# Graph network on one core: VectorE's register loads in the second layer, in pieces of four

### Which function is being tuned?

```python
h_src = (X @ W_src.T).reshape(n, H, D)
h_dst = (X @ W_dst.T).reshape(n, H, D)
e = _leaky_relu(e_src[src] + e_dst[dst])
a = _edge_softmax(e, dst, n)
m = a[:, :, None] * h_src[src]
h_neigh = jax.ops.segment_sum(m, dst, num_segments=n)
h_edge = (X_edge @ W_edge.T).reshape(-1, H, D)
e_edge = jnp.einsum('ehd,hd->eh', h_edge, attn_edge)
e2 = _leaky_relu(e_edge + e_dst[dst])
a2 = _edge_softmax(e2, dst, n)
h_edge_agg = jax.ops.segment_sum(a2[:, :, None] * h_edge, dst, num_segments=n)
h = h_dst + h_neigh + h_edge_agg
```

### What was edited?

In the second layer VectorE no longer loads all 32 registers at the top of the ring. It loads the first four `lasts` there, the other `lasts` four at a time behind the messages of slots 2, 6 and 10, for the slots that follow two later, and the `firsts` four at a time behind the messages of slots 0, 4, 8 and 12, ahead of the `add_sums` that uses the first of them. The order of the computing instructions in a slot is the same, and so is the first layer. A piece whose slots all lie outside the loop's valid range is left out.

```diff
--- before.py
+++ after.py
@@ -947,9 +947,14 @@
                         end()
 
                     def step_dve(i, valid):
-                        lasts = registers(mybir.EngineType.DVE, last_rel, i * RING - LAG_JOIN + PAD, RING, GE - 1)
-                        if layer == 1:
-                            firsts = registers(mybir.EngineType.DVE, group_first, i * RING - LAG_JOIN + PAD, RING, n_nodes)
+                        lasts, firsts = {}, {}
+
+                        def load(to, table, at, n, top):
+                            if at < RING and any(valid(k - LAG_JOIN) for k in range(at, at + n)):
+                                got = registers(mybir.EngineType.DVE, table, i * RING + at - LAG_JOIN + PAD, n, top)
+                                to.update(zip(range(at, at + n), got))
+
+                        load(lasts, last_rel, 0, RING if layer == 0 else GT, GE - 1)
                         for k in range(RING):
                             if layer == 0 and valid(k - 1):
                                 edge_logits(i, k - 1)
@@ -964,6 +969,10 @@
                                 end_total(i, k // BLK - 1)
                             if valid(k - LAG_MSG):
                                 messages(i, k - LAG_MSG)
+                            if layer == 1 and k % GT == 0:
+                                load(firsts, group_first, k, GT, n_nodes)
+                            if layer == 1 and k % GT == 2:
+                                load(lasts, last_rel, k + 2, GT, GE - 1)
                             if layer == 0 and of_block == [1]:
                                 take_max(i, k // BLK - 1)
                                 end_max(i, k // BLK - 1)
```

### What did one profiled run look like?

One profiled execution on the slowest core, in us unless ns is written; L12 is line 12 of the kernel. 1 busy time (PEld: TensorE's weight loads), 2 busy tenths in 40 slices (PEclk: granted clock), 3 DMA queues, 4 the chain that ended last, 5 costly groups with the idle time before them and its releaser, 6 DMA issues. The chain is left out here.

```text
span 5176.8 us, 102748 instructions
## 1 busy us (share of the span) xinstructions
PE 3452.6 (67%) x23782; PEld 3026.1 (58%) x23783; DVE 3330.3 (64%) x9454; ACT 1940.8 (37%) x4313; POOL 3297.1 (64%) x3357
## 2 busy tenths in 40 slices
PE   0856666666666666665006687878787887878786
PEld 0346556665555655655003577777777777777775
DVE  5556666666666666665874376767667676767676
ACT  0523333333333333333215244444444444444443
POOL 0077777777777777770530677777777777777771
PEclk9977888878888888885559698989898988989898
DMA  5666665556666666553004645544454545444444
GB/s 128 215 174 167 169 169 167 165 168 168 168 167 169 167 168 168 166 159 78 27 2 104 111 115 112 114 110 115 111 115 110 116 108 117 110 113 111 113 113 116
DMA packets 898714, 681.19 MB, mean 132 GB/s; under 512 B 440125, under 2 KB 742322, under 8 KB 898355
## 3 DMA queue, kind: packets, MB, share of 16 engines
q1 hardware_dynamic: 765547, 349.89, 27.0%
q0 software_dynamic: 133120, 330.78, 24.5%
HBM read 628.32 MB, written 51.80 MB: 131 GB/s over the span
## 5 line engine op out<-in xcount | busy, mean ns | idle before, releaser
L588 POOL DMA_INDIRECT ARENA<-hs_table,ARENA x1664 | 1589.3, 955 | 805.5 <-issue 476.4
L588 POOL DMA_INDIRECT ARENA<-qv_table,ARENA x1664 | 1577.8, 948 | 747.0 <-issue 487.2
L672 PE MATMUL banks<-ARENA 128*128 128x128 f32 x9984 | 1535.0, 312 | 446.8 <-ACT SUM L733 362.6
L672 PEld LDWEIGHTS banks<-ARENA 128*128 128x128 f32 x9984 | 1397.4, 221 | 524.2 <-issue 523.5
L829 DVE TENSOR_TENSOR ARENA<-ARENA,banks 128x512 f32<-128x512 f32 (+1 forms) x832 | 784.7, 943 | 2.1 <-PE banks L647 0.3
L705 ACT ACTIVATE ARENA<-banks 128x512 f32<-128x512 f32 (+1 forms) x832 | 498.8, 599 | 685.5 <-PE banks L609 582.5
L798 DVE TENSOR_TENSOR ARENA<-ARENA,banks 128x512 f32<-128x512 f32 x416 | 285.7, 687 | 714.2 <-DMA ARENA<-qv_table,ARENA 583.2
L625 PE MATMUL banks<-ARENA 128*128 128x132 f32 x3328 | 672.5, 337 | 0.0
L733 ACT COPY SUM<-banks 128x512 f32 x416 | 244.0, 587 | 1044.9 <-DVE ARENA L842 1040.6
L618 PEld LDWEIGHTS banks<-ARENA 128*128 128x128 f32 x3328 | 576.6, 246 | 56.4 <-issue 23.1
L618 PE MATMUL banks<-ARENA 128*128 128x128 f32 x3328 | 572.3, 329 | 16.2 <-DVE ARENA L798 9.2
(11 more groups left out here) (169 smaller groups left out, 3579.3 us busy)
## 6 DMA issues: line engine op xcount, KB each, us to landing
ARENA<-ks_table SPq DMA_DIRECT2D x1664, 64.0 KB
ARENA<-in_xe_T SPq DMA_DIRECT2D x416, 256.0 KB
ARENA<-qv_table,ARENA POOLq DMA_INDIRECT x1664
ARENA<-flag_table SPq DMA_DIRECT2D x416, 64.0 KB
ARENA<-hs_table,ARENA POOLq DMA_INDIRECT x1664
ARENA<-ed_table SPq DMA_DIRECT2D x1664, 3.0 KB
qv_table<-ARENA SPq DMA_DIRECT2D x100, 128.0 KB
ks_table<-ARENA SPq DMA_DIRECT2D x100, 128.0 KB
```

The source lines that it names most:

```text
L588: pool.indirect_dma_start(out=ring[k][:, j * width:j * width + row], out_offset=None, in_=table, in_offset=bass.IndirectOffsetOnAxis(ap=in ...
L672: last = nc.tensor.matmul(at, tile(msg[r % 2], j * S + s), tile(onehot[r % 2], j), start=j == 0, stop=j == GT - 1, skip_group_check=True)
```

### How fast was the old version?

| what | value |
|---|---|
| time, median of 3 (lowest, highest) | 5178.54 us (5178.19, 5180.72) |
| the profiled execution: its time, its span | 5178.55 us, 5176.8 us |
| busy in the whole span: PE, DVE, ACT, POOL | 3452.6, 3330.3, 1940.8, 3297.1 us |
| busy from 2900 to 4950 us (the second edge pass): PE, DVE, ACT, POOL | 1656.63, 1433.43, 912.50, 1478.96 us of 2050 |
| granted TensorE clock from 2900 to 4950 us | 0.89 |
| one messages multiply of the second layer on DVE (L829, 128x1024) | 1.21 us |
| one gather on POOL (L588), and the idle time ahead of it | 0.95 us and 0.30 us |

### Faster or slower?

Change in run time: -2.3%.

The changed kernel takes 5058.98 us (median of 4, 5057.51 to 5059.43) against 5178.36 us for the kernel before in the same session: a ratio of 0.9768, 95% interval 0.9751 to 0.9785, or 119.4 us less. The profiled execution has a span of 5055.7 us, and its mean granted TensorE clock is 0.839 against 0.828.

A forecast was written before the change was run, and what follows sets the result against it. VectorE paces the first half of each eight-slot block, TensorE the rest, with GpSimd's gathers as floor. Gain of 134 us less 39 us exposed loads gives 95 us less: 5083 us, range 5038 to 5135 us.

The forecast's parts named there:

- the stall at the turn of the ring: Second layer, turn of the sixteen-slot ring: all engines wait for VectorE, idle 7.08 us while its queue loads 32 registers.
- gross gain: Second layer without the stall: 3.1 us plus 2.0 us saved, 5.1 us a ring, 134 us over 26 rings.
- the second term: Half after the turn, reduce to long reciprocal: 20.09 against 18.08 us, 2.0 us more; TensorE starts late, at lower clock.
- The pieces: Loads four at a time, some 0.9 us each, mostly hidden behind the messages multiply; 1.5 us a ring exposed, 39 us.
- The evidence that the forecast gave: For loads hiding behind computing: TensorE loads 16 registers every four slots and stands idle at most 0.6 us for it.
- at most 0.22 us: Price of each of the 32 register loads in VectorE's queue at the turn, during 7.08 us idle.
- a floor of 80 us under the ring: GpSimd, second layer: 64 gathers of 1.25 us make 80 us of an 85.4 us ring; at most about 143 us gain.
- 26 turns in full: Second layer: the saving of 5.1 us a ring was counted over 26 rings, 134 us.
- The strongest way to the other side: Loads don't hide: three exposed 0.9 us pieces a block, 140 against 134 us gained; time near 5195 us; slower 0.07.
- a fixed cost: Some unsized cost in each piece of loads, added to the 140 us in the case ending near 5195 us.

### Why the change gained 119 us, and where the forecast of 95 us was off

**The main cause: the stall at the turn of the ring.** In the kernel before, VectorE's queue loaded 32 registers between the last slot of a ring of sixteen slots and the first of the next, two loads of 3.61 us, and VectorE stood idle for 7.08 us. ScalarE waits there for VectorE and TensorE for ScalarE, so the stall was everyone's:

```profile
3885.43 0.59 ACT L733 COPY ARENA<-banks 128x512 f32<-128x512 f32 x1 [5.61 <-DVE ARENA L842]
3887.27 0.58 PE L609 MATMUL banks<-ARENA,NODE 128*128 128x512 bf16 x1 [4.46 <-ACT ARENA L723]
```

The forecast said so, and it holds. With three of four gathers in the second layer, which takes GpSimd out of the way, a ring took 85.32 us with the loads at the top, 78.99 us with the loads in pieces, and 78.51 us with no loads at all. So the pieces save 6.3 us a ring, and the loads at the top cost between that and 6.8 us. The real kernel gets 4.9 us of it, 85.33 to 80.40 us. From the first reduce of the pass to the last that comes to 120.1 us, of the 121.1 us by which the two profiled executions differ.

**The forecast's gross gain, 5.1 us a ring: too small, by an error in the comparison.** It subtracted the half of the ring after the turn (41.13 us) from the half with the turn in it (44.27 us), 3.1 us, and then added 2.0 us because the half after the turn starts slowly. But the half used as the undisturbed one contained that slow start. Without it it is 41.1 - 2.0 = 39.1 us, and the two savings are 5.1 and 2.0 us, 7.1 us a ring; 6.3 to 6.8 us were measured. The mechanism of the second term is confirmed: from the reduce to the reciprocal the half after the turn took 20.07 us before and takes 18.05 us now, as the other half always did.

**The slow start is TensorE's clock, and less its late start.** Behind the stall of the kernel before, TensorE comes back from 4.46 us of idle time at a granted clock of 0.50, the lower of its two levels (1.2 and 2.4 GHz), and gets 1.00 again only at about 3892 us (stretch, length, busy us of PE, PEld, DVE, ACT, POOL, then the granted clock, the DMA share and GB/s):

```profile
3884.00:3885.00 1.00, 0.00 (x0) 0.00 (x0) 0.11 (x1) 0.00 (x0) 0.76 (x1) 1.00 0.83 268
3888.00:3889.00 1.00, 1.00 (x6) 0.86 (x6) 0.97 (x2) 0.96 (x2) 0.92 (x1) 0.50 0.32 73
3892.00:3893.00 1.00, 1.00 (x11) 1.00 (x10) 0.00 (x0) 0.00 (x0) 0.69 (x2) 0.98 0.50 74
```

The last matmuls of the slot that this L609 opens, and VectorE's `join_nodes` that waits for them; then the same in the undisturbed half of the same kernel, with its L609:

```profile
3890.68 2.66 PE L672 MATMUL banks<-ARENA 128*128 128x128 f32 x16
3893.38 0.17 DVE L840 TENSOR_TENSOR banks<-ARENA,banks 128x2 f32<-128x2 f32 x1 [1.81 <-PE banks L672]
```
```profile
3842.50 0.38 PE L609 MATMUL banks<-ARENA,NODE 128*128 128x512 bf16 x1
3844.29 2.00 PE L672 MATMUL banks<-ARENA 128*128 128x128 f32 x16
3847.25 0.15 DVE L840 TENSOR_TENSOR banks<-ARENA,banks 128x2 f32<-128x2 f32 x1
```

From L609 to the end of L672 TensorE needs 6.07 us at the turn (3887.27 to 3893.34 us) and 3.79 us in the undisturbed half, 2.3 us more at the lower clock. It also starts 0.5 us later against the reduce (0.62 us ahead of it instead of 1.12). Of these 2.8 us the undisturbed half has 0.96 us to spare ahead of L840, and the rest is the wait of 1.8 us. It stands in each of the 22 rings looked at, at 1.80 to 1.86 us, and never in the other half. With 0.18 us of a wait for ScalarE behind it, it is the 2.0 us. So by these rows the clock is the larger part, 2.3 of 2.8 us. In the changed kernel TensorE is busy around the turn, for 8.47 of the 8.5 us that end 0.7 us ahead of the reduce, and the clock stays at 1.00:

```profile
3823.90:3832.40 8.50, 8.47 (x77) 7.79 (x76) 4.52 (x10) 4.58 (x10) 6.57 (x7) 1.00 0.54 121
3832.40:3841.20 8.80, 7.74 (x69) 6.98 (x69) 7.97 (x24) 4.92 (x11) 6.67 (x8) 1.00 0.65 148
```

Before, TensorE was busy for 4.09 us of the first stretch, and the mean clock of the second was 0.72. The Trainium skill, page TensorE: Matmul & The Clock Gate, section "What's actually happening", says that the throttled state is the default and that activity releases it. By that rule a stall costs again after it has ended, and the trace agrees: 69 matmul records in 8.8 us at clock 1.00 against 52 at 0.72.

**The pieces: 1.5 us a ring were forecast, 0.5 us or less measured.** VectorE's queue works on while VectorE computes. With the pieces behind the messages multiply of 1.21 us, the load of 0.97 us runs inside it, and the next instruction is late by 0.15 us where a load of firsts stands between them, not at all behind the lasts. With the same pieces just ahead of the messages each left VectorE idle for some 1.0 us, and the kernel took 5121.5 us, 63 us more than the changed one: half of the gain hangs on what the loads stand behind. The Trainium skill, page Perfetto Trace Analysis, section "Sequencer Loop", says that the sequencer reads an instruction and, if it is one for the engine, pushes it into a queue, and that a control instruction it executes itself. By that rule a load overlaps only with engine work that was issued before it, as both runs show. The evidence that the forecast gave was weaker than it looked: TensorE's load of sixteen registers takes 1.1 us there, not the 3.6 us of VectorE's, so its idle time of 0.6 us showed less cover than was read from it. The forecast's "at most 0.22 us" a register, the idle time shared out over 32, also left out the part that was covered: a load of sixteen takes 0.226 us a register.

**GpSimd: named as a bound, and one that binds only with the right terms.** The forecast put a floor of 80 us under the ring, 64 gathers 1.25 us apart. Its own terms, 85.4 - 3.6 = 81.8 us, stay above it, so it took nothing off. With the right terms, 7.1 - 0.5 = 6.6 us, the ring would have come to 78.7 us, and the floor would have cut it to 80. This is what happened. The changed kernel runs at 80.40 us a ring, GpSimd starts its gathers back to back, and VectorE waits for a gather ahead of nearly every reduce (38 of 40 times from 3200 to 4800 us). With a quarter of the gathers left out the changed kernel fell by 46 us to 5012.9 us, while the kernel before did not move (5174.4 us, ratio 0.9999). With no loads at all but all gathers the kernel took 5065.6 us, no faster than with the pieces.

So the forecast's 95 us came from a gross gain 1.7 us a ring too small, an exposed cost 1.0 us too large, and 1.4 us of the gathers' floor not taken off, per ring: 3.6 + 1.7 + 1.0 - 1.4 = 4.9 us. How the 2.7 us split into 1.7 and 1.0 is less sure than their sum, as the run with no loads also shortens a step of each slot. That the miss is only 24 us is in part luck, since the floor took back half of the two errors. The forecast also counted 26 turns in full. All 26 had a stall (24 of 7.05 us or more, the first of 6.83, the last of 6.57 us), but the 120.1 us are worth 24.4 rings: at the first turn the next reduce had to wait for a gather in any case, by 0.51 us, and that half ring is no shorter in the changed kernel.

The strongest way to the other side, that the loads would not hide and the time would end near 5195 us, did not come, and was priced too high as well. Its sum gives 140 - 134 = 6 us more than before, 5185 us; the last 10 us were a fixed cost for which it had no row. With all the pieces exposed, the time was still 54 us below the kernel before. Seven idle times of 1.0 us spread over the ring cost 3.9 us (82.86 against the 78.99 us of pieces that hide, with the gathers out of the way), the rest falls into waits. One lump of 7.08 us at the turn costs 6.3 us: 2.65 us of it replace waits for TensorE, but the slow start comes on top.

**What stays open.** With only the firsts at the top again, 20 registers instead of 32, the idle time at the turn was 4.41 us and the kernel took 5075.2 us, 16 us more than with all in pieces. So the cost of a stall isn't in proportion to its length: the first 2.65 us replace two waits for TensorE, 1.21 us at the turn and 1.44 us in the next slot. That kernel's executions are wide apart, 5067.5 to 5086.4 us, for a reason that was not looked for. Whether the floor of the gathers is GpSimd's own work or the traffic was not parted, and neither was why a kernel with no loads at all runs at 80.74 us a ring, 0.3 us more than with the pieces.

### What carries over to other kernels?

A lump of queue work, here 32 register loads at the top of a hardware loop, can stop the engine for nearly all of its length, and every engine that waits for it; cut it up and put each piece behind the longest instruction of a slot, not ahead of it. When two stretches are compared to price a stall, check that the one taken as clean doesn't carry the stall's aftermath. And put the next engine's floor into the sum: here it took 1.4 of the 6.3 us a ring, and that is what faster gathers could still give.

### What did the runs show of the hardware that was not expected?

- A load of sixteen registers, from a table in SBUF, takes 3.61 us on VectorE's queue, 3.46 us on ScalarE's (in the first layer) and 1.1 us on TensorE's. One of four takes 0.96 us on VectorE's, so the price goes by the register, about 0.22 us for each of the twelve more, with some 0.1 us for the instruction. The Trainium skill, page Runtime: NRT & Kernel Launch, section "Instruction fetch mechanics", gives about 200 ns a register for the runtime's loads of registers from HBM. VectorE's and ScalarE's loads from SBUF, at 0.226 and 0.216 us, are near that; TensorE's, at 0.07 us, are not, and for them the measurement decides.
- TensorE's idle time of 4.46 us behind the stall was followed by matmuls at clock 0.50, and one slot's work took 6.07 instead of 3.79 us.
- GpSimd starts its gathers of 128 rows mostly 1.25 us apart when nothing holds it (1.256 us on average over 1274 in the changed kernel), 0.94 us of work and 0.30 us in which it waits for nothing that the profile shows:

```profile
3870.28 0.94 POOL L588 DMA_INDIRECT ARENA<-hs_table,ARENA  x1 [0.30 <-issue]
3871.53 0.94 POOL L588 DMA_INDIRECT ARENA<-hs_table,ARENA  x1 [0.30 <-issue]
3872.78 0.95 POOL L588 DMA_INDIRECT ARENA<-hs_table,ARENA  x1 [0.30 <-issue]
```
